# Fewer first fillers, folded products moved into graph layer two, scores of a second pair of heads moved ahead

### Which function is being tuned?

```python
def norm(x): return (x - x.mean(-1)) / sqrt(x.var(-1) + 1e-5)

# 1 linear attention, 16 heads of 16
q, k, v = elu(x @ Wq.T) + 1, elu(x @ Wk.T) + 1, x @ Wv.T          # per head
x = norm(x + ((q @ (k.T @ v)) / (q @ k.sum(rows) + 1e-6)) @ Wo.T)
# 2 graph attention, two layers of 8 heads; the 256 x 256 block x is the edge mask
h = ctx
for l in (0, 1):
    feat = h @ W[l]                                               # 8 heads of 32
    e = leaky_relu(feat @ a_self[:, None] + feat @ a_neigh[None, :], 0.2) - 1e10 * (1 - x)
    h = elu(softmax(e) @ feat + b[l])
x = norm(x + h)
# 3 ternary feed-forward, 682 hidden: tern(w) = clip(round(w / mean|w|), -1, 1) * mean|w|
x = norm(x + (silu(x @ tern(w1).T) * (x @ tern(w3).T)) @ tern(w2).T)
# 4 causal attention with rotary positions, 16 heads of 16
x = norm(x + softmax(mask(rope(q) @ rope(k).T / 4)) @ v @ Wo.T)
# 5 latent attention, 16 heads, keys and values from ctx
kv = rope(ctx)
s = (x @ Wq @ w_kc_q @ W_qr) @ (kv @ W_kr).T                       # per head
x = norm(x + (softmax(s) @ kv) @ w_kc_kv.T @ Wo.T)
# 6 eight experts, each row weighted over its best two
x = norm(x + sum_e weight[e] * (silu(x @ wi_0[e]) * (x @ wi_1[e])) @ wo[e])
```

### What was edited?

Stage a begins with 6 fillers instead of 12; layer two of stage b loses five fillers between its units and one at its end, the step to stage c loses three of five, and stage e both of its own. The order of the folded products stays; more of them are done in layer two and right behind it: by the end of stage b all of "e" are done, of which two stood in stage c, and stage c keeps one "k". In stage c the last quantisation of weights goes ahead of the last rest of the split product. In stages d and e the scores of groups 2 and 3 go ahead of the second keys and values (d) and of the third and fourth queries (e, whose banks change); in stage d evictions wait one group longer, and the masking of the second queries moves from group 1 to group 3.

```diff
@@ -210,7 +210,7 @@
         block = ctx.enter_context(nc.Block())
 
         LAG = 3
-        LAG_D, LAG_E = 2, 3
+        LAG_D, LAG_E = 3, 3
         UNITS = 2 * GH
 
         FOLDS = [("b", 0), ("b", 1), ("c", 0), ("c", 1), ("c", 2), ("e", 0), ("e", 1), ("e", 2), ("e", 3), ("k", 0), ("k", 1),
@@ -218,8 +218,9 @@
         FOLD_SIZE = {"b": 16, "c": 8, "e": 4, "k": 4}
         FOLD_ORDER = [(f, i) for f, (product, _) in enumerate(FOLDS) for i in range(FOLD_SIZE[product])]
         FOLD_B, FOLD_Q, FOLD_O = 2, 13, 9
-        FOLD_BANKS = (5, 7, 5, 7, 5, 7, 5, 7, 0, 7, 0, 5, 0, 5)
-        FOLD_BESIDE = [0, 0, 4, 4, 4, 0, 3, 3, 6] + [4] * 4 + [0, 4, 0]
+        FOLD_BANKS = (5, 7, 5, 7, 5, 7, 4, 2, 6, 7, 0, 5, 0, 5)
+        FOLD_BESIDE = [0, 0, 4, 4, 4, 0, 3, 3, 7] + [6, 5, 5, 4, 1, 5, 0]
+        FOLD_TAIL = (4, 5)
         FOLD_BESIDE_D = 1
 
 
@@ -264,14 +265,13 @@
         EDGE_BANKS, HALF_BANK = (0, 1, 6), 3
 
 
-        KEEP_BUSY_A = (12, 1, 8)
-        KEEP_BUSY = (5, 4, 5, 11)
-        KEEP_BUSY_E = (2,)
-
-        KEEP_BUSY_B = [3, 4, 2, 2, 1, 0, 1, 1] + [0, 2, 1, 1] + [1, 0, 1, 0]
-
-        KEEP_BUSY_SEAM = (3, 4)
-        LAST_C = FOLD_ORDER.index((4, 0))
+        KEEP_BUSY_A = (6, 1, 8)
+        KEEP_BUSY = (2, 4, 5, 11)
+        KEEP_BUSY_E = ()
+
+        KEEP_BUSY_B = [3, 4, 2, 2, 1, 0, 1, 1] + [0, 0, 0, 0] + [1, 0, 0, 0]
+
+        KEEP_BUSY_SEAM = (3, 3)
         ROW_BANKS, SUM_BANKS, LOGIT_BANKS = (3, 1), (0, 3), (3, 4)
         WEIGHTS_OF = (slice(0, 2), slice(2, 3))
 
@@ -280,7 +280,7 @@
 
         Y_BANKS = {0: (5, 7), 1: (0, 1), 2: (5, 6), 3: (0,), 4: (0,), 5: (5,)}
         D_PROJECTED, D_SCORES, D_MIXED = (1, 2, 6, 7), (4, 5, 1, 2), 3
-        E_SCORES, E_MIXED = (3, 4, 5, 1), 2
+        E_QUERIES, E_SCORES, E_MIXED = (2, 0), (3, 4, 5, 1), 2
 
         def norm_index(L, t):
             return NORMS.index((L, t))
@@ -601,19 +601,17 @@
                         node_rows(1, 0)
                     else:
                         nodes_back(0)
-                        fold(LAST_C - 4, LAST_C)
+                        fold(folds_before(UNITS), folds_before(UNITS) + FOLD_TAIL[0])
                     gat_mix(2 * l + 1)
                     if l == 0:
                         fold(folds_before(GH), folds_before(GH + 1))
                         node_rows(1, 1)
                     else:
                         keep_busy(claim(3), KEEP_BUSY_SEAM[1])
-                        fold(LAST_C, LAST_C + 4)
+                        fold(folds_before(UNITS) + FOLD_TAIL[0], folds_before(UNITS) + sum(FOLD_TAIL))
                         nodes_back(1)
                 weight_sums(1)
-                fold(LAST_C + 4, LAST_C + 8)
-                fold_piece(5)
-                fold_piece(6)
+                fold(folds_before(UNITS) + sum(FOLD_TAIL), FOLD_ORDER.index((9, 0)))
 
             def stage_c():
                 keep_busy(claim(TURNED[1]), KEEP_BUSY[0])
@@ -635,7 +633,8 @@
                     last.then_inc(h_ps, 1)
                     if k == 0:
                         turn_context()
-                    fold_piece(7 + k)
+                    if k == 1:
+                        fold_piece(9)
                 for t in range(TT):
                     claim(Y_BANKS[2][t], (r_done, 2 * TT + t + 1))
                 for k in range(HC):
@@ -651,7 +650,7 @@
                                 last.then_inc(y_ready, 1)
 
             def stage_d():
-                fold_piece(7 + HC // 2)
+                fold_piece(10)
                 fold_piece(11)
                 keep_busy(claim(TURNED[1]), KEEP_BUSY[1])
                 norm_transposes(2, TT)
@@ -733,10 +732,10 @@
                 keys(0)
                 queries(1)
                 scores(0)
+                scores(2)
                 keys(1)
                 values(0)
                 values(1)
-                scores(2)
                 for m in range(AH // 2):
                     first = FOLD_ORDER.index((12, 0)) + FOLD_BESIDE_D * m
                     fold(first, first + FOLD_BESIDE_D)
@@ -768,7 +767,7 @@
                 pe.wait_ge(fo_done, FOLD_Q)
 
                 def queries(i):
-                    ps = claim(1 + i % 2, (qc_done, i + 1))
+                    ps = claim(E_QUERIES[i % 2], (qc_done, i + 1))
                     for j in range(2):
                         m = 2 * i + j
                         for c in range(DC):
@@ -1014,23 +1013,23 @@
                         for h in (SLOPES_AFTER.get(k, ()) if l == 0 else range(k + 2, min(k + 3, GH))):
                             slopes(l * GH + h)
                         if 2 <= k < GH + 2:
-                            for f in range(3):
+                            for f in range(4):
                                 if folded_at(f) == n - 2:
                                     fold(f)
                         if k == GH - 1:
                             node_exp(2 * l)
                         if n == 8 and l == 0:
                             weight_abs(1)
-                    if l:
-                        fold(3)
                     node_exp(2 * l + 1)
                 weight_abs(2)
                 table(ACT.Silu)
-                for n in (4, 5, 6):
+                act.wait_ge(abs_done, 3)
+                for n in (4, 5, 6, 7):
                     fold(n)
 
             def stage_c():
                 norm_moves(1, TT)
+                fold(8)
                 for k in range(HC // 2):
                     act.wait_ge(h_ps, k + 1)
                     if k >= 2:
@@ -1041,9 +1040,10 @@
                         copy(KVT[:], bank[0][:, 0:S]).then_inc(kvt_done, 1)
                     act.wait_ge(c_g, k + 1)
                     copy(hg_hi[:, 2 * k:2 * k + 2, :], hg[:, k % 2, :].rearrange("p (a n) -> p a n", a=2)).then_inc(c_hi, 1)
-                    fold(7 + k)
+                    if k == 1:
+                        fold(9)
                 table(ACT.Exp)
-                fold(7 + HC // 2)
+                fold(10)
                 fold(11)
 
             def stage_d():
@@ -1052,6 +1052,12 @@
                 act.wait_ge(ld["strip"], 16)
                 masked_queries(0)
                 for k in range(AH // 2 + LAG_D):
+                    m = k - LAG_D
+                    if m >= 0 and m % 2:
+                        act.wait_ge(d_pt, m + 1)
+                        if m >= 4:
+                            act.wait_ge(d_av, m - 3)
+                        copy(ptd[:, m % 4, :], bank[6 + m % 2][:]).then_inc(d_eva, 1)
                     if k < AH // 2:
                         act.wait_ge(d_max, k + 1)
                         if k >= 4:
@@ -1060,7 +1066,7 @@
                             last = act.activation(pd[:, k % 4, u * S:(u + 1) * S], ns_d[:, k % 2, u * S:(u + 1) * S], ACT.Exp,
                                                   bias=nmin_d[:, k % 4, u:u + 1], scale=-1.0, accum_out=sum_d[:, k % 4, u:u + 1])
                         last.then_inc(d_exp, 1)
-                    if k == 1:
+                    if k == 3:
 
                         act.wait_ge(d_v_ps, 1)
                         act.wait_ge(d_zero, 1)
@@ -1071,12 +1077,6 @@
                                 last = copy(to[:, t, :, e, e, :], v[:, t, :, e, :])
                         last.then_inc(d_v, 1)
                         masked_queries(1)
-                    m = k - LAG_D
-                    if m >= 0 and m % 2:
-                        act.wait_ge(d_pt, m + 1)
-                        if m >= 4:
-                            act.wait_ge(d_av, m - 3)
-                        copy(ptd[:, m % 4, :], bank[6 + m % 2][:]).then_inc(d_eva, 1)
                     if k == 8:
                         fold(12)
 
@@ -1092,7 +1092,7 @@
                 norm_moves(3, 1)
                 def move_queries(i):
                     act.wait_ge(qc_ps, i + 1)
-                    copy(qc[:, 2 * i:2 * i + 2, :], bank[1 + i % 2][:, 0:2 * P].rearrange("p (a n) -> p a n", a=2)).then_inc(qc_done, 1)
+                    copy(qc[:, 2 * i:2 * i + 2, :], bank[E_QUERIES[i % 2]][:, 0:2 * P].rearrange("p (a n) -> p a n", a=2)).then_inc(qc_done, 1)
                 move_queries(0)
                 move_queries(1)
                 for k in range(PAIRS + LAG_E):
@@ -1320,11 +1320,14 @@
                 for k in range(HC // 2):
                     dve.wait_ge(c_silu, k + 1)
                     dve.tensor_tensor(hg[:, k % 2, :], silu_c[:, k % 2, :], bank[3 + k % 2][:], ALU.mult).then_inc(c_g, 1)
+                    if k == HC // 2 - 1:
+                        ternary_part(6 + k)
                     dve.wait_ge(c_g, k + 1)
                     dve.wait_ge(c_hi, k + 1)
                     dve.tensor_tensor(hg_lo[:, 2 * k:2 * k + 2, :], hg[:, k % 2, :].rearrange("p (a n) -> p a n", a=2),
                                       hg_hi[:, 2 * k:2 * k + 2, :].bitcast(F32), ALU.subtract).then_inc(c_lo, 1)
-                    ternary_part(6 + k)
+                    if k < HC // 2 - 1:
+                        ternary_part(6 + k)
```

(7 more changed lines are left out.)

### What does the profiler show before the change?

How to read it: one execution, slowest core, us unless ns; L and a number is a source line. 1 busy time by engine, 2 the same in 40 slices (tenths; PEclk the granted TensorE clock), 3 DMA queues, 4 the chain that set the end, 5 groups by cost and what they waited for, 6 DMA issues and landing times.

```text
span 172.4 us, 2998 instructions; the slowest of 8 cores (171.0 to 172.4 us)
## 1 busy us (share of the span) xinstructions
PE 158.3 (92%) x1035; PEld 119.3 (69%) x1035; DVE 99.8 (58%) x315; ACT 87.0 (50%) x243; POOL 46.2 (27%) x66
## 2 busy tenths in 40 slices
PE   6999999999999999899879989899987989999990
PEld 5886898886899687778657767657754565465660
DVE  1046489977899967465645698541697334421213
ACT  2032879892799868166521777612785301422220
POOL 2400125639634504950111233210242101000001
PEclk9998999999999999999999999999999999999997
DMA  5999899999606402007999000191000000000000
GB/s 163 200 321 258 190 214 389 350 216 386 228 6 207 162 0 96 3 0 184 311 265 316 25 0 4 36 278 55 0 2 0 0 4 0 0 0 0 0 0 30
DMA packets 5683, 21.11 MB, mean 122 GB/s; under 512 B 1253, under 2 KB 2277, under 8 KB 5093
## 3 DMA queue, kind: packets, MB, share of 16 engines
q1 hardware_dynamic: 5669, 20.93, 41.8%
HBM read 20.80 MB, written 0.13 MB: 121 GB/s over the span
## 4 chain that ended last, share of the span: by engine, by line
PE 52%; issue 20%; DVE 16%; ACT 9%; POOL 2%; POOLq 0%; DVEq 0%; ACTq 0%
PE bank L347 7%; PE bank L352 7%; PE bank L632 4%; PE bank L555 3%; DVE nl L1238 3%; PE bank L811 2%; PE bank L562 2%; PE bank L678 2%; ACT pb L1104 2%; PE bank L700 2%; ACT pb L1006 2%; PE bank L516 2%; PE bank L821 2%; PE bank L727 2%; DVE nmax_e L1401 2%
## 5 line engine op out<-in xcount | busy, mean ns | idle before, releaser
L352 PE MATMUL bank<-warm 128*128 128x512 f32 x75 | 25.2, 457 | 1.4 <-DVE warm L1192 1.4
L1469 POOL TENSOR_TENSOR rstd<-mean_var,minus_half 128x1 f32<-128x1 f32 x9 | 5.2, 581 | 67.8 <-DVE mean_var L1176 67.8
L347 PE MATMUL bank<-ident_block,pb 128*128 128x128 f32 x128 | 19.9, 278 | 3.2 <-POOL pb L1475 1.4
L347 PEld LDWEIGHTS bank<-ident_block,pb 128*128 128x128 f32 x128 | 14.7, 142 | 8.4 <-issue 3.1
L352 PEld LDWEIGHTS bank<-warm 128*128 128x128 f32 x75 | 14.8, 211 | 5.7 <-DVE warm L1192 1.4
L1475 POOL TENSOR_SCALAR pb<-pb,sum_b 128x256 f32<-128x256 f32 x16 | 13.3, 830 | 16.2 <-DVE sum_b L1160 16.2
L1006 ACT ACTIVATE pb<-nl,nmax_b 128x256 f32<-128x256 f32 x32 | 16.0, 505 | 2.3 <-DVE nmax_b L1238 2.1
L1238 DVE CUSTOM_DVE_ANT_0 nl<-nl,ft_mask 128x256 f32<-128x256 f32 x32 | 14.3, 486 | 0.3
L1442 DVE SCALAR_TENSOR_TENSOR ptb<-bank,combine,ptb 128x256 f32<-128x256 f32 x8 | 3.9, 484 | 14.0 <-ACT ptb L1127 14.0
L1060 ACT ACTIVATE pb<-fold_qr,nmin_d 128x256 f32<-128x256 f32 x16 | 8.0, 497 | 6.1 <-DVE nmin_d L1365 6.1
L896 ACT ACTIVATE ptb<-bank 128x512 f32<-128x512 f32 (+1 forms) x18 | 8.9, 495 | 2.4 <-PE bank L347 2.4
(11 more groups left out here) (194 smaller groups left out, 349.5 us busy)
## 6 DMA issues: line engine op xcount, KB each, us to landing
raw<-ffn_dram SPq DMA_DIRECT2D x3, 768.0 KB, 20.3
fold_o<-moe_dram SPq DMA_DIRECT2D x3, 768.0 KB, 8.6
raw<-moe_dram SPq DMA_DIRECT2D x3, 768.0 KB, 9.7
fold_q<-m_q_dram SPq DMA_DIRECT2D x1, 2048.0 KB, 28.5
fold_o<-m_o_dram SPq DMA_DIRECT2D x1, 2048.0 KB, 27.0
fold_kcq<-m_kcq_dram SPq DMA_DIRECT2D x1, 1536.0 KB, 18.9
fold_q<-moe_dram SPq DMA_DIRECT2D x2, 768.0 KB, 7.4
fold_kcq<-wd_qkv_dram SPq DMA_DIRECT2D x1, 1280.0 KB, 7.1
```

The lines of the kernel that those rows point to most:

```text
L347: return pe.transpose(dst, src, ident[:])
L352: pe.matmul(b[:], warm[:, 0:P], warm[:], start=True, stop=True)
```

### What were the times without the change?

| | before |
|---|---|
| median of 3 runs | 174.2 us (174.18 to 175.03) |
| the profiled execution's own time | 174.23 us |
| span of its slowest core, 2998 instructions | 172.4 us |
| TensorE busy | 158.3 us (92%) |
| VectorE busy | 99.8 us (58%) |
| ScalarE busy | 87.0 us (50%) |
| GpSimd busy | 46.2 us (27%) |
| fillers on TensorE, 75 of them | 25.2 us, 457 ns mean |
| chain that ended last | TensorE 52%, issue 20%, VectorE 16%, ScalarE 9% |

### What was predicted before the run?

TensorE, 92% busy, was taken to bound the kernel almost everywhere. Gains of 1.3 + 2.5 + 0.8 + 1.2 = 5.8 us, cut to 5.0 for new waits, gave 169.2 us, 8 times in 10 between 167.0 and 172.0.

### What happened to the run time?

The kernel now needs 2.6% more time.

The changed kernel takes 178.68 us (178.67 to 179.01 in 4 runs) against 174.19 us, a ratio of 1.0258 with an interval of 1.0233 to 1.0282. The forecast was 169.2 us. In the experiments further down many cores ran at a mean granted clock of 0.82 to 0.91, with the kernel before as well (191 us), so a time given there is that of an execution whose eight cores all had 0.95 or more, spans and lengths of stages are those of such cores, and where there are none only the ratio to the kernel before is used.

The account below looks back on a forecast made before the run.

Parts of the forecast that it names:

- Softmax attention: Softmax attention: earlier scores shorten about 2 us of TensorE waits, but later masked queries may hold the next scores; gain 0.8 us.
- The start: Start of the kernel: six fillers fewer free up to 2.7 us before the first projection, which may run slowly; gain 1.3 us.
- the strongest way to a slower kernel: Start and attention: TensorE pauses, three projections at half pace, masked queries stall attention; 5 us lost, about 175.5 us; slower 0.06.
- Graph layer two: Graph layer two: loses five fillers and gains seven folded matmuls; about even, zero.
- the step to the ternary block: Seam before the ternary stage: three of five fillers go, 0.8 us, then VectorE's last quantisation binds; gain 0.4 us.
- Ternary block: Ternary stage: one folded piece leaves the path, 1.0 us, and matmuls run ahead of the moved quantisation, 1.1 us.
- Latent attention: Latent attention: bank wait of 0.22 us and two fillers, 0.6 us, go, and later waits shrink a little; gain 1.2 us.

### Why was the prediction wrong?

The main cause of the slowdown is one moved call. ScalarE's masking of the second queries in softmax attention went from behind the exponentials of group 1 to behind those of group 3, while TensorE needs its result right behind the first turn. TensorE paused 3.59 us, and the granted clock then went from the upper level (1.00, 2.4 GHz) to the lower (0.50, 1.2 GHz) for about ten microseconds. With the call alone put back the changed kernel took 171.50 and 171.45 us in the two executions with a clock of 0.99 or more on every core, against 178.68 as changed and 174.19 before. With the call alone moved in the kernel before, that kernel took 1.032 times as long.

- **Softmax attention, forecast as a gain of 0.8 us: a loss of 5.77 us.** This is the step that failed. The forecast saw that the masked queries come later and "may hold the next scores", and deducted 1.2 us for it from a gain of 2 us; the call cost 7.4 us in this stage. Two things were mis-sized. The call's place was not followed through the engines: behind the exponentials of group 3 it depends on VectorE's extremes of group 3, which come after the second keys' rotary terms and two divisions, so it ended at 101.48 us where the scores could have started at about 98.3, when the second keys were ready. And the clock behind the pause was left out: with the wait filled by 15 fillers the kernel took 173.88 us, so on the slowest core 4.6 of the 7.4 us are the slow clock and 2.8 are the late scores. The gain itself was there: without the late call the stage took 17.97 us against 19.59 before, 1.6 us less, where the forecast had put 2.
- **The clock behind the pause.** TensorE was busy for 0.42 us in the stretch of 98 to 102 us, and from 104 to 112 us the granted clock was 0.50; with the wait filled it was 1.00 throughout. The Trainium skill tells of this in "TensorE: Matmul & The Clock Gate", section "HAM oscillation — how this bites in real kernels": an engine that waits too long between its matmuls is throttled, and the work behind the wait starts at half pace. The traces agree on the half pace, but not everywhere on where it starts: on the slowest core the first 0.7 us behind the wait still had a clock of 1.00.
- **The start, forecast as a gain of 1.3 us: no gain.** The forecast had the first six fillers end near 4.2 us and the keys' weights land just then, by the 3.1 us that they took on one core of the kernel before; it had deducted half of the gain for a first projection at the fillers' slow pace. In the changed kernel the weights took 3.2 to 4.0 us over the eight cores. On the slowest core they took 3.7, TensorE waited 0.65 us, and the first projection took 3.75 us instead of 1.73; on a core that hardly waited it still took 3.16. Layer two began at 44.06 us in the mean of the eight cores, before and after, but the latest core began 0.68 us later (45.42 against 44.74). The case that the forecast named as the strongest way to a slower kernel had this pause and a stalled attention in it, but put the price, 5 us, on the start; it lay in attention, and a slower kernel had been given 6 chances in 100. With the twelve fillers back and the rest as changed, the cores of like clock had spans of 174.7 to 177.2 us, against 172.4 to 177.2.
- **Graph layer two, forecast as even, and the step to the ternary block, forecast as a gain of 0.4 us: together a gain of 0.08 us** (25.76 against 25.84 us from the node features to the ternary block). VectorE's last quantisation ahead of that block ended at 71.14, and TensorE waited 0.81 us for it.
- **Ternary block, forecast as 2.1 us without that step: 1.35 us.** The direction was right, the size not: with the folded pieces gone the chain runs through VectorE's products, splits and quantisations (79.82 to 82.55 in the chain of waits), and TensorE waits for them, 0.73 us at 80.54 for instance.
- **Latent attention, forecast as 1.2 us: 0.52 us, counted to the end of the span.** The bank wait and the fillers went; the later waits did not shrink: on TensorE three of them took 0.42, 0.95 and 0.62 us before and after, and one grew from 0.24 to 0.56.

So the rest of the change is worth 2.7 us (174.19 less 171.45), about half of the 5.0 us forecast, and one call behind the wrong group cost 7.2 (178.68 less 171.45).

### What carries over to other kernels?

When a call moves on an engine that is not the bottleneck, list who waits for its result and write down the chain that now precedes it, across all engines: here a 0.7 us call, two groups later, stalled the engine that sets the time. Price a new pause of TensorE with the half-pace stretch behind it, not only by its own length; in this stage the second part was the larger. And a change of many parts can hide one bad part under several good ones: the table of block starts, subtracted, found it at once.

### What was not expected of the hardware?

The same pause had a different price on each core. On the slowest core of the changed kernel the clock was still 1.00 during the 3.59 us in which nothing ran, fell 0.7 us later, and stayed at 0.50 to about 112.5 us although TensorE's records fill that time without a gap. On three of the eight cores it fell already during the pause, up to 0.9 us before its end; on the others 0.4 to 1.6 us behind it. The stretch at 0.50, added up from the granted clock in steps of half a microsecond, was 6.8 us on one core, 10.2 on six and 13.7 on one, and softmax attention took 23.80, 25.20 to 25.40 and 26.53 us on them. Against the 20.75 us with the wait filled, that is an estimated 0.42 to 0.45 us lost for each microsecond at the lower level.

At the start, the cores of one execution differ by when the weights land. With six fillers, which took 2.92 or 2.93 us on every core, the first projection began at 4.28 us on one core and at 6.42 us on another; the first took 2.84 us for it, the second 3.75 (timelines of the changed kernel with the masking put back, its first and its second core):

```profile
4.28 2.84 PE L373 MATMUL bank<-wa,XT 128*128 128x256 f32 x8
```

```profile
6.42 3.75 PE L373 MATMUL bank<-wa,XT 128*128 128x256 f32 x8 [2.06 <-DMA wa<-wa_k_dram]
```

Layer two began at 42.74 and 45.82 us on them, and that difference of 3.1 us stood to the end: their spans were 166.8 and 169.9 us. With twelve fillers the spread was about half as large and came mostly from the fillers themselves, which took 4.42 us on one core and 5.49 us on another. The slowest of eight cores sets the time, so the early core's gain is lost.
